# A two-layer graph attention kernel: the opening in another order, first weights in halves, and both deviations of a group ahead of its sums

## The chip, the cores and the metric

The kernel runs on one core of a Trainium2 chip. The time is the device time of one execution in microseconds, as a median over several executions. The profile is one further execution of the same program; its times count from the start of its span.

## The reference

There are N = 4096 nodes with D = 128 features, and a dense 4096 x 4096 int32 adjacency matrix with about two entries per row. Two attention layers, each with a residual and a layer norm:

```python
# layer 0
h = feat @ W.T + b;  logits = (h @ w1 + b1)[:, None] + (h @ w2 + b2)[None, :]
coefs = softmax(leaky_relu(logits, 0.01) + where(adj > 0, 0, -1e9), axis=-1)
x = layernorm(x + coefs @ x)
# layer 1
h = x @ W1;  e = leaky_relu((h @ a1)[:, None] + (h @ a2)[None, :], 0.2)
att = softmax(where(adj > 0, e, -1e12), axis=1)
out = layernorm(x + elu(att @ h))
```

## The kernel before, in words

The exponential of a leaky sum splits into a maximum of two products, so the unnormalised coefficient of column node j and row node i is factor_b(j) · mask(j, i) · max(r(i), factor_t(j)). factor_b goes into the values (`values[:, jt, :]`, 32 tiles of 128 nodes, column 0 holding factor_b itself, which gives the softmax's denominator), and VectorE makes the rest in one operation per tile (`make_weights`, L771): a 128 x 1024 tile of weights from the row factors `r_rows`, the column of factor_t and the mask's bytes. TensorE multiplies values by weights (`products`, L1006): two blocks of 512 columns, each of which is two records in the trace, so a tile has four records.

The rows i are worked in four groups of 1024 per layer. A layer and a group are a segment (0 to 7), with 32 tiles each. Weights lie in a ring of four places; a new tile waits until TensorE is done with the one four before. The segments with layer 0 also read the adjacency: a chunk is 512 rows by 512 columns, 1 MB, in two halves; there are 64 chunks (`load_chunk` on the SP queue, three slots). For chunk n, ScalarE makes the mask in two halves (`make_mask(n)`, L481), TensorE turns four 128 x 128 pieces (`turn_mask(n)`, L942), and ScalarE stores them (`store_mask(n)`, L489). A step is four tiles of a group and needs two chunks; the mask of layer 0 stays in SBUF and serves layer 1. In the first step TensorE turns chunk 2 + jt after tile jt; later it turns one after every second tile. ScalarE's order is written out: `for n in range(2, CHUNKS)`: store n, make n + 2, and further work hung on certain n, such as `store_r0` at n = 12.

Ahead of segment 0 lies the opening. TensorE turns features of two blocks and scores them, VectorE scores the six others (L678) and takes the extremes of all scores (L686, L688). TensorE turns the extremes (L961), adds the biases' share (L963, L965), VectorE takes the maximum (L691), makes a diagonal (L695), and TensorE spreads it (L967): the bound of the exponents. VectorE makes of it the arguments of the first row factors (L707, two halves of 512, against two products L959 and L968), ScalarE the factors (L497, L498), their exponentials (L502) and the values' column (L504). VectorE makes the first eight tiles of values (`make_value`, L715), GpSimd the other 24 (L402) and then the sum of x (L410 to L418). The row factors of groups 1 to 3 of layer 0 are made in `make_r_args` (VectorE, L727), then `store_r0` (ScalarE: exponential L511, copy L513, store), with TensorE's turn L974 between the two (`turn_r0`, behind tile 17 of segment 0).

While a segment runs, the group before it is finished, in two blocks e of 512 rows: TensorE turns the aggregate (L1025), VectorE adds it to the residual and takes the moments (`add_rows`, L785 to L815, at tile 7 and tile 13), GpSimd makes the deviation's reciprocal (`make_rstd`, L428), VectorE the shift (`shift_rows`, L819, at tile 10 and tile 16), ScalarE normalises (`normalise`, L553), GpSimd adds the rows into `x1_sum` (`sum_rows`, L438, four operations), and VectorE scores them for layer 1 (`score_rows`, L828, at tile 17 and tile 23). GpSimd's queue goes deviation, sums, deviation, sums. The sums are waited for by the reload of the residual's buffers (`load_resid`, ScalarE's queue) and by the mean of layer 1's values near the end of segment 4.

## Time and profile before

| | |
|---|---|
| median of 3 runs | 530.42 us (530.26 to 530.65) |
| profiled execution | 530.68 us, its span 528.9 us |
| TensorE busy | 499.9 us (95%) |
| VectorE busy | 424.0 us (80%) |
| ScalarE busy | 234.3 us (44%) |
| GpSimd busy | 120.5 us (23%) |
| mean granted TensorE clock | 0.989 |

A busy share is an average over stretches with different limits. What counts here is where TensorE has a gap, or where its records take longer than in other places, and which engine ended the gap. A timeline row gives the start, the time (of one instruction, or of a run of equal ones) and, in brackets, the idle time of that engine ahead of it and what ended it. Ends of matmul records are modelled, so starts are the safer thing to subtract.

### The profile page before, as it was taken

The numbers are of one execution on the slowest core, as the hardware profiler recorded it, in microseconds if no ns is written. First come the engines' busy times: TensorE is split into PE (matmuls) and PEld (weight loads), VectorE is DVE, ScalarE is ACT, GpSimd is POOL, SyncE is SP. The second block draws the span as 40 slices with busy tenths as digits, with TensorE's granted clock in tenths as the row PEclk, the third lists the DMA queues.
The fourth block names the chain that finished last, engine by engine and source line by source line (L and its number), as shares of the span: only waits on it lengthen the run. The fifth ranks groups of instructions, "written<-read, shape, count | busy, mean of one in ns | idle before, by whom it ended". The sixth has DMA issues, their size and how long they took to land.

```text
span 528.9 us, 4946 instructions
## 1 busy us (share of the span) xinstructions
PE 499.9 (95%) x1437; PEld 243.2 (46%) x1437; DVE 424.0 (80%) x863; ACT 234.3 (44%) x418; POOL 120.5 (23%) x100
## 2 busy tenths in 40 slices
PE   6699799999999999999999989999999999999990
PEld 5354445544445445454444434444444444444440
DVE  4679856697967979679797999899988999699322
ACT  3776636767766677666763104022102111013133
POOL 0399950012200123000320133012201130031111
PEclk9999989999999999999999999999999999999996
DMA  8999759888988889888731000100020011001100
GB/s 299 387 386 366 244 192 328 279 276 295 308 275 296 275 283 306 286 288 265 253 130 40 1 20 21 40 1 23 18 79 1 3 37 40 2 0 40 40 20 22
DMA packets 43977, 85.43 MB, mean 162 GB/s; under 512 B 3049, under 2 KB 3374, under 8 KB 43950
## 3 DMA queue, kind: packets, MB, share of 16 engines
q1 hardware_dynamic: 39504, 76.56, 42.5%
q10 hardware_dynamic: 4446, 8.56, 4.6%
q8 instruction: 12, 0.20, 0.2%
q14 instruction: 15, 0.12, 0.1%
HBM read 80.87 MB, written 4.23 MB: 161 GB/s over the span
## 4 chain that ended last, share of the span: by engine, by line
PE 83%; DVE 8%; ACT 3%; POOL 2%; issue 2%; DMA 1%; ACTq 0%; POOLq 0%; DVEq 0%
PE acc L1006 75%; PE turned L942 5%; DVE weights L771 4%; ACT mask L481 2%; PE misc L1037 1%; POOL x_sum L438 1%; DVE mask_t L678 1%; DVE agg L828 1%; ACT rows L553 1%; DMA mask_t<-in_L_gnn_b_dram 1%; PE misc L1025 1%; POOL rstd L428 1%; DVE rows L785 0%; DVE rows L793 0%; PE acc L968 0%
## 5 line engine op out<-in xcount | busy, mean ns | idle before, releaser
L1006 PE MATMUL acc<-weights,values 128*128 128x512 f32 x752 | 341.9, 599 | 6.9 <-DVE weights L771 6.9
L771 DVE SCALAR_TENSOR_TENSOR weights<-r_rows,factor_t,mask_t 128x1024 f32<-128x1024 f32 x188 | 239.9, 1307 | 45.3 <-PE acc L1006 41.7
L1006 PEld LDWEIGHTS acc<-weights,values 128*128 128x128 f32 x752 | 137.8, 192 | 154.0 <-issue 139.9
L481 ACT ACTIVATE mask<-adj_in 128x1024 fp8e4<-128x1024 int32 x128 | 127.9, 1048 | 3.5 <-DMA adj_in<-in_adj_dram 3.4
L1006 PE MATMUL acc<-mask_t,values 128*128 128x512 f32 x272 | 119.0, 592 | 0.0
L771 DVE SCALAR_TENSOR_TENSOR mask_t<-r_rows,factor_t,mask_t 128x1024 f32<-128x1024 f32 x68 | 88.5, 1351 | 4.2 <-PE acc L1006 4.2
L1006 PEld LDWEIGHTS acc<-mask_t,values 128*128 128x128 f32 x272 | 51.4, 190 | 63.1 <-issue 59.8
L489 ACT ACTIVATE mask_t<-turned 128x512 f32<-128x512 f32 x64 | 38.2, 597 | 82.4 <-PE turned L942 81.2
L428 POOL TENSOR_TENSOR rstd<-variance,half_neg 128x4 f32<-128x4 f32 x16 | 27.0, 1685 | 180.8 <-DVE variance L815 180.8
L942 PEld LDWEIGHTS turned<-ident,mask 128*128 128x128 f32 x256 | 33.1, 145 | 34.5 <-issue 34.2
L553 ACT ACTIVATE adj_in<-adj_in,shift_n,rstd 128x128 f32<-128x128 f32 x32 | 13.2, 482 | 78.0 <-DVE shift_n L819 78.0
L443 POOL TENSOR_TENSOR adj_in<-adj_in 128x512 f32<-128x512 f32 x8 | 14.7, 1843 | 122.6 <-ACT adj_in L648 122.6
L438 POOL TENSOR_TENSOR x_sum<-x_sum,rows 128x128 f32<-128x128 f32 x31 | 26.0, 840 | 63.2 <-ACT rows L553 61.4
L402 POOL TENSOR_SCALAR values<-mask_t,factor_b 128x127 f32<-128x127 f32 x24 | 35.2, 1478 | 20.2 <-ACT values L504 20.2
L942 PE MATMUL turned<-ident,mask 128*128 128x128 f32 x256 | 39.6, 280 | 0.0
L547 ACT ACTIVATE agg<-acc 128x512 f32<-128x512 f32 x16 | 9.5, 594 | 59.3 <-PE acc L1006 44.4
L553 ACT ACTIVATE rows<-rows,shift_n,rstd 128x128 f32<-128x128 f32 x32 | 13.1, 482 | 12.1 <-DVE shift_n L819 12.1
L828 DVE SCALAR_TENSOR_TENSOR agg<-rows,u_rows 128x128 f32<-128x128 f32 x64 | 17.2, 322 | 0.3
L648 ACT ACTIVATE adj_in<-adj_in,recip 128x128 f32<-128x128 f32 x32 | 10.2, 390 | 14.0 <-DVE recip L857 14.0
L843 DVE TENSOR_SCALAR empty<-misc 128x2 f32<-128x2 f32 x16 | 1.8, 153 | 17.0 <-PE misc L1037 17.0
L819 DVE SCALAR_TENSOR_TENSOR shift_n<-mean_twice,rstd 128x4 f32<-128x4 f32 x16 | 2.5, 158 | 10.8 <-POOL rstd L428 10.8
L567 ACT ACTIVATE factor_r<-score,bound_t 128x4 f32<-128x4 f32 x8 | 2.3, 288 | 19.9 <-DVE agg L828 19.9
(132 smaller groups left out, 207.8 us busy)
## 6 DMA issues: line engine op xcount, KB each, us to landing
adj_in<-in_adj_dram SPq DMA_DIRECT2D x128, 512.0 KB, 4.3
mask_t<-in_L_gnn_inlayer_dram SPq DMA_DIRECT2D x8, 256.0 KB, 5.1
mask_t<-in_x_dram SPq DMA_DIRECT2D x4, 512.0 KB, 10.2
r_rows<-r_dram ACTq DMA_DIRECT2D x4, 512.0 KB, 4.2
rows<-in_x_dram ACTq DMA_DIRECT2D x8, 256.0 KB, 3.6
x_dram<-rows ACTq DMA_DIRECT2D x8, 256.0 KB, 3.4
adj_in<-x_dram SPq DMA_DIRECT2D x8, 256.0 KB, 2.6
out_dram<-adj_in ACTq DMA_DIRECT2D x8, 256.0 KB, 2.0
```

Of the source, the lines that this page charges most:

```text
L402: G.tensor_scalar(values[:, t, 1:D], x_in[:, t, 1:D], x_in[:, t, 0:1], factor_b[0][:, t:t + 1], ALU.subtract, ALU.mult).then_inc(values_by ...
L428: G.tensor_tensor(rstd[:, :], variance[:, :], half_neg[:, :], ALU.pow).then_inc(rstd_made, 1)
L438: G.tensor_tensor(x1_sum[:, :], x1_sum[:, :], rows[e % 2][:, s, :], ALU.add).then_inc(sum_added, 1)
L443: G.tensor_tensor(relu_pos[f % 2], relu_pos[f % 2], flat(rows1[f % 2][:, :, :]), ALU.add).then_inc(resid_added, 1)
L481: A.activation(mask[:, n % 2, h * 2 * BLOCK:(h + 1) * 2 * BLOCK], flat(adj_in[:, n % SLOTS, 2 * h:2 * h + 2, :]), ACT.Relu, scale=BIG, sat ...
L489: A.activation(mask_t[:, g, q, u * BLOCK:(u + 1) * BLOCK], turned[n % 2][:, :], ACT.Copy).then_inc(mask_stored, 1)
L553: ins = A.activation(tiles[:, s, :], tiles[:, s, :], ACT.Identity, bias=shift_n[:, s:s + 1], scale=rstd[:, s:s + 1])
L648: ins = A.activation(relu_pos[par][:, piece], raw[par][:, piece], ACT.Relu, scale=recip[:, s:s + 1])
L771: V.scalar_tensor_tensor(place_of(n), r_rows[:, seg % 2, :], factor_t[layer][:, jt:jt + 1], mask_bytes(g, q, k, 0, GROUP), ALU.max, ALU.mu ...
L828: ins = V.scalar_tensor_tensor(agg[:, s * D:(s + 1) * D], rows[e % 2][:, s, :], 1.0, u1_rows[:, k, :], ALU.mult, ALU.mult, accum_out=score ...
L942: ins = turn(turned[n % 2][:, k * P:(k + 1) * P], words[:, k, :], ident[:, :])
L1006: ins = mm(acc[seg % 2][b][:, :], values[:, jt, :], place_of(n)[:, b * BLOCK:(b + 1) * BLOCK], start=jt == 0, stop=jt == TILES - 1)
```

## The change

- Opening: `b_wide` is made by VectorE early, TensorE does the two bias products ahead of the extremes' turn, and turns chunk 0 before it waits for the diagonal. ScalarE copies factor_b into the values ahead of the two exponentials of the row factors.
- First weights: the four tiles of step 0 in segment 0 are made as halves of 512 rows (`make_first`), first the four tiles' first halves, then their second halves; TensorE multiplies in that order (`first_products`), and turns chunks 2 to 5 behind the second halves.
- Row factors of groups 1 to 3: their exponential is issued at n = 11 (`make_r0`), behind the mask of chunk 13; the copy and store stay at n = 12.
- GpSimd: for the blocks of layer 0, two at a time, both deviations, then both blocks' sums.

```diff
--- before.py
+++ after.py
@@ -229,6 +229,7 @@
         mask_made = sem("mask_made")
         mask_turned = sem("mask_turned")
         mask_stored = sem("mask_stored")
+        first_ready = sem("first_ready")
         weights_ready = sem("weights_ready")
         products_done = sem("products_done")
         agg_kept = sem("agg_kept")
@@ -442,10 +443,12 @@
                 pool.wait_ge(relu_pos_made, f + 1)
                 G.tensor_tensor(relu_pos[f % 2], relu_pos[f % 2], flat(rows1[f % 2][:, :, :]), ALU.add).then_inc(resid_added, 1)
 
-            for e in range(BLOCKS):
+            for e in range(0, BLOCKS, 2):
                 make_rstd(e)
+                make_rstd(e + 1)
                 sum_rows(e)
-                if e == BLOCKS - 3:
+                sum_rows(e + 1)
+                if e == BLOCKS - 4:
                     pool.wait_ge(mask_made, 2 * CHUNKS)
                     G.memset(ones1, 1.0).then_inc(ones1_made, 1)
             for e in range(BLOCKS, ALL):
@@ -496,19 +499,21 @@
             k0 = 1.0 - SLOPE[0]
             A.activation(factor_b[0][:, :], score0[:, :, 1], ACT.Exp, bias=bound_n[0][:, :]).then_inc(factors_made, 1)
             A.activation(factor_t[0][:, :], score0[:, :, 1], ACT.Exp, scale=-k0, bias=bound_t[0][:, :]).then_inc(factors_made, 1)
+            act.wait_ge(factors_made, 1)
+            A.activation(values[:, :, 0], factor_b[0][:, :], ACT.Copy).then_inc(factors_made, 1)
             for h in range(2):
                 act.wait_ge(first_r_args_made, h + 1)
                 half = r_rows[:, 0, h * BLOCK:(h + 1) * BLOCK]
                 A.activation(half, half, ACT.Exp, scale=k0).then_inc(r_first_ready, 1)
-            act.wait_ge(factors_made, 1)
-            A.activation(values[:, :, 0], factor_b[0][:, :], ACT.Copy).then_inc(factors_made, 1)
             store_mask(1)
             make_mask(2)
             make_mask(3)
 
-            def store_r0():
+            def make_r0():
                 act.wait_ge(r_args_made, 1)
                 A.activation(factor_r0, factor_r0, ACT.Exp, scale=k0).then_inc(r_factors_made, 1)
+
+            def store_r0():
                 act.wait_ge(r_turned, 1)
                 A.activation(r_tiles, misc[1][0:TILES, 0:P], ACT.Copy).then_inc(r_tiles_kept, 1)
                 act.wait_ge(r_tiles_kept, 1)
@@ -594,6 +599,8 @@
                 if n + 2 < CHUNKS:
                     make_mask(n + 2)
                 g, at = divmod(n, 2 * BLOCKS)
+                if n == 11:
+                    make_r0()
                 if n == 12:
                     store_r0()
                 if n == 10:
@@ -669,6 +676,7 @@
             dve.wait_ge(vec_kept, 1)
             for k in range(2):
                 V.tensor_copy(w_wide[:, k * P:(k + 1) * P], w_cols[:, k:k + 1].to_broadcast([P, P])).then_inc(w_wide_made, 1)
+            V.tensor_copy(b_wide, w_cols[:, 2:3].to_broadcast([P, P])).then_inc(b_wide_made, 1)
             dve.wait_ge(u_rows_done, 1)
             V.tensor_copy(u0_rows, misc[0][:, 0:2 * P]).then_inc(u_rows_kept, 1)
             dve.wait_ge(u_rows_kept, 1)
@@ -686,7 +694,6 @@
             V.reduce_max(extremes[:, 0:1], score0[:, :, 1], AX.X)
             dve.wait_ge(negated_made, 1)
             V.reduce_max(extremes[:, 1:2], negated, AX.X).then_inc(extremes_made, 1)
-            V.tensor_copy(b_wide, w_cols[:, 2:3].to_broadcast([P, P])).then_inc(b_wide_made, 1)
             dve.wait_ge(ext_turned, 1)
             V.reduce_max(ext_row[:, :], misc[1][0:2, 256:256 + P], AX.X).then_inc(ext_row_made, 1)
             V.reduce_sum(shift[:, :], misc[1][:, 404:406], AX.X).then_inc(shift_made, 1)
@@ -756,9 +763,7 @@
                 n = seg * TILES + jt
                 q, k = divmod(jt, K)
                 if jt == 0:
-                    if seg == 0:
-                        dve.wait_ge(r_first_ready, 2)
-                    else:
+                    if seg > 0:
                         dve.wait_ge(r_loaded[seg % 2], 16 * ((seg + seg % 2) // 2))
                     if seg > GROUPS:
                         dve.wait_ge(weights_ready, seg * TILES)
@@ -770,6 +775,15 @@
                     dve.wait_ge(products_done, done_with(tile_before(n)))
                 V.scalar_tensor_tensor(place_of(n), r_rows[:, seg % 2, :], factor_t[layer][:, jt:jt + 1],
                                        mask_bytes(g, q, k, 0, GROUP), ALU.max, ALU.mult).then_inc(weights_ready, 1)
+
+            def make_first(jt, h):
+
+                if jt == 0:
+                    dve.wait_ge(r_first_ready, h + 1)
+                    dve.wait_ge(mask_stored, h + 1)
+                ins = V.scalar_tensor_tensor(place_of(jt)[:, h * BLOCK:(h + 1) * BLOCK], r_rows[:, 0, h * BLOCK:(h + 1) * BLOCK],
+                                             factor_t[0][:, jt:jt + 1], mask_bytes(0, 0, jt, h * BLOCK, BLOCK), ALU.max, ALU.mult)
+                ins.then_inc((first_ready, weights_ready)[h], 1)
 
             def add_rows(e):
 
@@ -866,9 +880,15 @@
 
             for t in range(3):
                 make_value(t)
+            for h in range(2):
+                for jt in range(K):
+                    make_first(jt, h)
+                    if h == 0 and jt == 0:
+                        make_value(3)
             for jt in range(TILES):
-                make_weights(0, jt)
-                if jt + 3 < VECTOR_VALUES:
+                if jt >= K:
+                    make_weights(0, jt)
+                if 3 < jt + 3 < VECTOR_VALUES:
                     make_value(jt + 3)
                 if jt in (5, 7, 9, 11, 13, 15):
                     score_first(BY_VECTOR[(jt - 5) // 2])
@@ -957,16 +977,16 @@
             score_features(0)
             score_features(1)
             mm(acc[1][0][:, :], u1_wide, feat_t[:, 0:BLOCK], start=True, stop=True).then_inc(s1_rows_done, 1)
-            pe.wait_ge(extremes_made, 1)
-            turn(misc[1][0:2, 256:256 + P], extremes[:, :], ident[:, :])
             pe.wait_ge(b_wide_made, 1)
             mm(misc[1][:, 404:406], b_wide, w_cols[:, 0:2], start=True, stop=False)
             pe.wait_ge(biases_loaded, 16 * 2)
-            mm(misc[1][:, 404:406], ones[0:1, :], b_two, start=False, stop=True).then_inc(ext_turned, 1)
+            mm(misc[1][:, 404:406], ones[0:1, :], b_two, start=False, stop=True)
+            pe.wait_ge(extremes_made, 1)
+            turn(misc[1][0:2, 256:256 + P], extremes[:, :], ident[:, :]).then_inc(ext_turned, 1)
+            turn_mask(0)
             pe.wait_ge(ext_diag_made, 1)
             mm(misc[1][:, 400:402], ones[0:2, :], ext_diag[:, :], start=True, stop=True).then_inc(bound_done, 1)
             mm(acc[1][1][:, :], u1_wide, feat_t[:, BLOCK:2 * BLOCK], start=True, stop=True).then_inc(s1_rows_done, 1)
-            turn_mask(0)
             turn_mask(1)
 
             def turn_r0():
@@ -990,6 +1010,14 @@
                 pe.wait_ge(x_summed, 1)
                 pe.wait_ge(u1_kept, 1)
                 mm(misc[0][:, 256:256 + D], ones, x_sum, start=True, stop=True).then_inc(mean_done, 1)
+
+            def first_products(jt, h):
+                if h == 0:
+                    pe.wait_ge(values_ready, jt + 1)
+                pe.wait_ge((first_ready, weights_ready)[h], jt + 1)
+                ins = mm(acc[0][h][:, :], values[:, jt, :], place_of(jt)[:, h * BLOCK:(h + 1) * BLOCK], start=jt == 0, stop=False)
+                if h == 1:
+                    ins.then_inc(products_done, 1)
 
             def products(seg, jt, blocks):
                 n = seg * TILES + jt
@@ -1048,9 +1076,14 @@
                 pe.wait_ge(sum_wide_kept, 1)
                 mm(misc[0][:, D:2 * D], sum_wide, project[:, 0:D], start=True, stop=True).then_inc(mean_done, 1)
 
+            for jt in range(K):
+                first_products(jt, 0)
             for seg in range(LAST):
                 for jt in range(TILES):
-                    products(seg, jt, (0, 1))
+                    if seg == 0 and jt < K:
+                        first_products(jt, 1)
+                    else:
+                        products(seg, jt, (0, 1))
                     step = seg * BLOCKS + jt // K
                     if seg < GROUPS:
                         if step == 0:
```

## Rows read from the trace of the kernel before

**Rows 1.** The profile's page, part 4: the chain that ended last, by engine.

```profile
PE 83%; DVE 8%; ACT 3%; POOL 2%; issue 2%; DMA 1%; ACTq 0%; POOLq 0%; DVEq 0%
```

**Rows 2.** Timeline, opening: start, us, engine, line, op, shape, count, idle before with releaser.

```profile
7.86 0.42 DVE L673 COPY mask_t<-misc 128x256 f32<-128x256 f32 x1 [1.77 <-PE misc L954]
...
11.74 2.06 PE L959 MATMUL acc<-mask_t 128*128 128x512 f32 x2
...
14.08 0.37 PE L961 MATMUL misc<-ident,extremes 128*2 128x128 f32 x1 [0.29 <-DVE extremes L688]
...
14.73 0.58 PE L965 MATMUL misc<-mask_t 1*128 1x2 f32 x2
...
15.85 1.06 ACT L481 ACTIVATE mask<-adj_in 128x1024 fp8e4<-128x1024 int32 x1 [0.31 <-DMA adj_in<-in_adj_dram]
...
18.76 0.81 DVE L707 TENSOR_SCALAR r_rows<-acc,bound_r,spread 128x512 f32<-128x512 f32 x1 [0.62 <-PE acc L968]
...
21.84 0.91 DVE L715 TENSOR_SCALAR values<-mask_t,factor_b 128x127 f32<-128x127 f32 x3 [2.27 <-ACT values L504]
```

**Rows 3.** Chain of waits in order of time, first layer's start: start, us, what.

```profile
24.09 3.75 PE acc L1006 x4
...
27.84 0.85 PE turned L942 x4
...
28.70 1.92 PE acc L1006 x4
...
35.37 3.44 PE acc L1006 x8
```

**Rows 4.** Timeline, ScalarE, the mask of chunk 5, both halves.

```profile
31.60 2.00 ACT L481 ACTIVATE mask<-adj_in 128x1024 fp8e4<-128x1024 int32 x2
```

**Rows 5.** Windows: busy us (instructions) of PE, PEld, DVE, ACT, POOL; PEclk, DMA share, GB/s.

```profile
14.00:30.00 16.00, 11.44 (x28) 6.79 (x29) 9.66 (x23) 9.83 (x16) 8.09 (x7) 1.00 1.05 387
```

**Rows 6.** Timeline at chunk 13 and the first turn of the row factors.

```profile
53.90 0.30 DVE L727 TENSOR_SCALAR mask_t<-mask_t,bound_r,spread 128x32 f32<-128x32 f32 x1
...
59.86 1.99 ACT L481 ACTIVATE mask<-adj_in 128x1024 fp8e4<-128x1024 int32 x2
...
63.70 2.28 DVE L771 SCALAR_TENSOR_TENSOR weights<-r_rows,factor_t,mask_t 128x1024 f32<-128x1024 f32 x1
...
65.62 0.22 ACT L511 ACTIVATE mask_t<-mask_t 128x32 f32<-128x32 f32 x1
...
65.89 0.29 PE L974 MATMUL misc<-ident,mask_t 128*32 128x128 f32 x1 [2.69 <-ACT mask_t L511]
```

**Rows 7.** Chain of waits, the eight passes behind that stall.

```profile
66.18 5.18 PE acc L1006 x8
```

**Rows 8.** Windows, two of those microseconds, columns as in rows 5.

```profile
68.00:70.00 2.00, 2.00 (x4) 0.80 (x3) 0.73 (x1) 0.00 (x0) 1.84 (x3) 0.52 0.60 221
```

**Rows 9.** Timeline, GpSimd, VectorE and TensorE in the second segment, columns as rows 2.

```profile
124.99 1.52 POOL L438 TENSOR_TENSOR x_sum<-x_sum,rows 128x128 f32<-128x128 f32 x3
...
126.47 1.01 POOL L428 TENSOR_TENSOR rstd<-variance,half_neg 128x4 f32<-128x4 f32 x1
...
127.52 0.16 DVE L819 SCALAR_TENSOR_TENSOR shift_n<-mean_twice,rstd 128x4 f32<-128x4 f32 x1 [2.76 <-POOL rstd L428]
...
130.83 0.60 PE L942 MATMUL turned<-ident,mask 128*128 128x128 f32 x4
...
131.95 3.70 PE L1006 MATMUL acc<-weights,values 128*128 128x512 f32 x8 [0.52 <-DVE weights L771]
...
135.57 4.17 POOL L438 TENSOR_TENSOR x_sum<-x_sum,rows 128x128 f32<-128x128 f32 x4 [8.09 <-ACT rows L553]
```

**Rows 10.** Timeline, VectorE and TensorE in the fifth segment.

```profile
294.36 1.13 DVE L785 SCALAR_TENSOR_TENSOR rows<-mean_row,empty,rows 128x128 f32<-128x128 f32 x4
...
306.15 1.60 DVE L785 SCALAR_TENSOR_TENSOR rows<-mean_row,empty,rows 128x128 f32<-128x128 f32 x4
...
311.92 8.42 PE L1006 MATMUL acc<-weights,values 128*128 128x512 f32 x19 [1.57 <-DVE weights L771]
```

## The prediction

> **What bounds the kernel now.** I read the chain that ended last first. TensorE holds 83% of it [rows 1]. So this kernel's time is TensorE's own work plus the moments when TensorE has nothing to do, and only those moments can be gained. The chain in order of time and TensorE's timeline then show four places where it stands still or runs slowly, and the change touches all four.
>
> The first is the opening. TensorE's first product starts at 24.09, and four records of 512 columns take 3.75 us, 0.94 each, where eight take 3.44 later, 0.43 each [rows 3]. The four turns behind them take 0.85 [rows 3], where four later ones take 0.60 with the last one's tail [rows 9]; I reckon 0.43 for four at the high level, half of 0.85. That is the 1.2 GHz level against 2.4 GHz. The granted clock of this stretch reads 1.00 all the same [rows 5], so here I go by the durations. The low level ends near 28.9, 4.8 us after the first product.
>
> The second is the turn of layer 0's row factors. It waits 2.69 us for ScalarE's exponential, which stands behind the whole of chunk 14's mask [rows 6]. The wait costs more than itself: the next eight records take 5.18 us in place of 3.44 [rows 7], at a granted clock of 0.52, the lower level [rows 8].
>
> The third occurs three times, once each in segments 1 to 3. VectorE waits 2.76 us for the odd block's deviation, since GpSimd makes four sums ahead of it [rows 9]. VectorE's lead does not cover this, and TensorE then waits 0.52 by the record. By starts it is more: the four turns begun at 130.83 issue in 0.43, the product could start at 131.26 and starts at 131.95, so 0.69 is lost. The two alike ones lose 0.77 and 0.76 by the same count.
>
> The fourth is segment 4, where VectorE is late by its own load and TensorE waits 1.57 [rows 10].
>
> **The opening, step by step.** The bias products move ahead of the turn of the extremes. The spread of b moves to where VectorE stands idle 1.77 us [rows 2], so it costs nothing; without that cover it would cost a few tenths. The two bias products now issue behind the first score product, whose two records start at 11.74 and take 2.06 [rows 2]: from 13.5 on, and they need twice the distance of 14.25 to 14.73, about 1.0, so until 14.5. Then comes the turn, 0.37, done near 14.85. Before, the chain from the turn at 14.08 ended with the last bias record at 14.73 + 0.58 = 15.31 [rows 2]. I take 0.5 us off the bound, and all behind it moves by that.
>
> Chunk 0's turns (0.86 at the low level) now lie between 14.75 and 15.6, while VectorE makes the diagonal (ready 15.6), so they cover each other. Were they late, each turn would delay the bound by 0.21. VectorE's second row argument, 18.76 + 0.81 before [rows 2], ends at 19.07. ScalarE is in chunk 1's mask until 15.85 + 1.06 = 16.91 [rows 2]. It then stores chunk 0 and makes the factors at once, where it used to stand waiting for the turns. Its copy of the factors ends near 18.1, so VectorE's first three values, 0.83 before the next operation where the row says 0.91 [rows 2], end at 19.85 rather than 22.67.
>
> The first weights are halves. The trace has no such form; the row argument over 512 columns at 0.81 [rows 2] bounds it above, half of a full weights operation (1.25 to 1.3) bounds it below at 0.63, and I take 0.7. So TensorE starts at 20.55, 3.5 us earlier. Eight halves cost VectorE 5.6 against 4.9, and they supply a half every 0.7 where TensorE at the low level uses one in 1.87, so TensorE is not starved.
>
> What is late next is the ordering. TensorE makes all four first halves before the second half of tile 0 and the turn of chunk 2. That is ten records ahead of that turn instead of four. With 4.8 us at 0.94 and the rest at 0.43, the ten take 4.8 + 2.1 = 6.9 and the turn 0.45. It ends at 27.9, against 28.70 [rows 3]. So 3.5 us have become 0.8. Behind this turn ScalarE does store, mask, store, mask, and its fourth item, chunk 5's mask, ended at 31.60 + 2.00 = 33.60 [rows 4], 4.9 behind the turn. TensorE's remaining work up to the turn of chunk 5 used to be 6.2 us there, and is now only 3.4. So a **new wait** comes up: chunk 5 is ready at 32.8, its turn takes 0.45, and tile 4 starts at 33.3. Before it was 35.37 [rows 3]. The opening brings 2.1 us. Bounds: if the low level lasted twice as long (4.8 more), 2.4 of that would be lost and the gain would be nothing; the best case is set by the transfers. Chunk 1's second half was there at 15.85 [rows 2]; to chunk 5's end there are 5.77 MB more, which at 387 GB/s [rows 5] take 14.9, so 30.8; mask and turn then allow tile 4 at 32.3, a gain of 3.1. The waits at chunks 4 and 5 are each about 1 us, shorter than 1.57, after which TensorE's records stay fast.
>
> **The row factors.** Their exponential moves behind chunk 13's mask, which ended at 61.85 [rows 6] and now ends 2.1 us earlier, as all does. The arguments were made at 54.2 [rows 6]. TensorE reached its turn near 63.2, so 1.1 us of cover remain; without it the wait would come back. The exponential lasts 0.22. What stays behind in ScalarE's queue, the copy and its store to memory, starts no later than before, and no DMA moves. The gain is 2.69 and 5.18 − 3.44 = 1.74, which with the lead-in is 4.5 us. Next late could be VectorE, slowed to 2.28 per tile beside GpSimd's additions [rows 6] where TensorE takes 1.72 to 2.16, but it has a lead: tile 21's weights were done at 65.98 [rows 6], and TensorE without the stall would want them at 63.2 + 0.1 + three tiles of 1.72 + one turn of 0.43 = 68.9. Four more tiles at 0.34 each lose 1.4 of that 2.9. I cost it at nothing, and at 2 us at most.
>
> **The deviations.** The odd block's deviation needs that block's moments and the even block's normalisation, both there when the sums used to start. It passes one copy and three additions, 1.52 for the three [rows 9], so about 2.1 us go. One deviation takes 1.01 while VectorE waits [rows 9]. The wait has another now, the sums behind it, whose only readers are a reload that ScalarE issues after the odd block's normalisation and the mean at the end of segment 4. VectorE's weights come 2.1 earlier, 1.4 ahead of TensorE's need. The sums then run beside VectorE, 4.17 for four instead of about 0.5 each [rows 9], and cost it something: four operations took 1.60 instead of 1.13 beside such sums [rows 10], so some 0.12 each, 0.5 in all. The stall goes whole: 0.69 + 0.77 + 0.76 = 2.2 us. In segment 4 the even sums leave the way to the moments (0.5 gained) but fall on the weights behind them; I take 0.4, between −0.3 and 0.6.
>
> The page "SBUF — State Buffer" of the Trainium skill (Who interferes with whom) says that a VectorE instruction with two SBUF inputs and a GpSimd one that reads SBUF lock each other out for the whole instruction. By that the moved sums would stop VectorE for all of their time and the sum would be 5.7 us in place of 9.2. Four sums in 4.17 beside a working VectorE agree that GpSimd loses; VectorE's 1.60 for 1.13 says that it loses less than the whole.
>
> **Sum.** 2.1 + 4.5 + 2.2 + 0.4 = 9.2 us. The profiled execution took 530.68, the median 530.42, 0.26 apart; 530.68 − 9.2 = 521.5, and against the median 521.2.
>
> **Rivals.**
> (a) TensorE's clock rises early, since it stands still for 1.5 us ahead of its first product, no longer 4. Then the transfers set tile 4: gain 3.1 for 2.1, 520.2. Against it, records stayed at the low level through the busy stretch from 11.74 (2.06 for two). Chance 0.15.
> (b) The sums lock VectorE out: 4 × 0.5 = 2.0 us per group less 1.4 of lead leaves a stall of 0.6 where 0.7 was; three groups give 0.4 instead of 2.2, and segment 4 loses 1.3 instead of gaining 0.4: 524.7. The 2.28 of rows 6 speaks for it, the 1.60 of rows 10 against. Chance 0.1.
> (c) VectorE, without TensorE's pause, falls behind in tiles 20 to 25: up to 2 us of the 4.5 come back, 523.2. Chance 0.12.
> (d) The deviations' move does nothing, since the normalisation was what came last: 523.4. Against it, GpSimd goes from sum to deviation without a break, 124.99 to 126.47 [rows 9]. Chance 0.04.
> (e) Slower: with waits between the first tiles TensorE stays at 1.2 GHz, as it did up to 28.9. Each tile costs 4 × 0.51 more and each turn 0.43. With all 16 records of tiles 0 to 3 and four turns so, tile 4 would start at 20.55 + 15.0 + 3.4 = 39.0, 3.6 late; through tile 7 it is 3.6 + 8.2 + 0.9 = 12.7 late, less the other 7.1 is 5.6 slower, 536.0. It decides from the end of tile 5 on, where 3.6 + 4.1 + 0.4 passes 7.1 by the 1 us that can be told. Chance 0.02.
>
> **How the numbers follow.** The forecast has 0.57 and gives 521.2. The range 519.5 to 524.7 takes (a) to (d) with the bounds of the opening and leaves out some 0.15. A difference under 0.2%, about 1.1 us and what a measurement of this kernel can tell, counts as none. Same, 0.02, needs most gains to fail at once; slower, 0.02, is (e).
>
> **What would show it.** First product at about 20.5; ten slow-then-fast records ahead of chunk 2's turn near 27.9; TensorE waiting for ScalarE's mask ahead of chunk 5's turn; tile 4 near 33.3. No wait at the row factors' turn and no granted clock near 0.5 behind it. VectorE's wait for the odd deviation near 0.6, none of TensorE's in segments 1 to 3. I am wrong if the wait at the factors stays or if TensorE waits for weights in the groups.

## The result, and the profile after

The changed kernel takes 521.80 us (median of 4, 520.73 to 522.86) against 530.53 for the kernel before on the same chip: ratio 0.9835, 95% interval 0.9817 to 0.9854, or 8.7 us. The forecast was 521.2 with a range of 519.5 to 524.7. The profiled execution took 522.56, its span is 520.8 (before 528.9).

The chain by engine on the page, which answers to [rows 1], has more TensorE, less VectorE, ScalarE and GpSimd, and DMA at 2% for 1%:

```profile
PE 88%; DVE 6%; DMA 2%; ACT 1%; issue 1%; POOL 0%; ACTq 0%; POOLq 0%; DVEq 0%
```

The timeline of the opening answers to [rows 2, 4]:

```profile
14.03 0.37 PE L985 MATMUL misc<-ident,extremes 128*2 128x128 f32 x1 [2.28 <-DVE extremes L696]
...
17.59 1.06 PE L962 MATMUL turned<-ident,mask 128*128 128x128 f32 x4
...
20.21 4.59 PE L1018 MATMUL acc<-weights,values 128*128 128x512 f32 x10 [1.57 <-DVE weights L784]
...
24.64 0.60 PE L962 MATMUL turned<-ident,mask 128*128 128x128 f32 x4
...
28.96 1.06 ACT L484 ACTIVATE mask<-adj_in 128x1024 fp8e4<-128x1024 int32 x1 [0.71 <-DMA adj_in<-in_adj_dram]
...
30.31 1.06 ACT L484 ACTIVATE mask<-adj_in 128x1024 fp8e4<-128x1024 int32 x1 [0.30 <-DMA adj_in<-in_adj_dram]
...
31.42 0.66 PE L962 MATMUL turned<-ident,mask 128*128 128x128 f32 x4 [2.09 <-ACT mask L484]
...
31.91 5.30 PE L1034 MATMUL acc<-weights,values 128*128 128x512 f32 x8
```

The turn of the extremes is the last thing of its step now and starts as soon as VectorE is done (14.03). The first product starts at 20.21, 3.9 us earlier. Its ten records take 4.43 us up to the turn at 24.64: 0.44 each, the high level at once. The four turns at 17.59 were still slow, 1.06 where the later four take 0.60. Chunk 2's turn is thus three microseconds ahead of the forecast, and it is transfers that come last: ScalarE waits 0.71 and then 0.30 for chunk 5's halves, its mask is done at 31.37, and TensorE has waited 2.09. Tile 4 starts at 31.91. Then the price: eight records in 5.13 us by the chain, where the next eight take 3.44 (in place of [rows 3]):

```profile
32.08 5.13 PE acc L1034 x8
...
37.65 3.44 PE acc L1034 x8
```

The windows of that time, columns as in [rows 5], show what it was. The granted clock rises ahead of the first product (0.79 on average from 18 to 20) and goes to 0.50 behind tile 4's start:

```profile
18.00:20.00 2.00, 0.65 (x4) 0.24 (x2) 2.00 (x6) 1.35 (x4) 0.00 (x0) 0.79 1.06 385
...
31.40:33.00 1.60, 1.58 (x6) 0.88 (x7) 1.60 (x9) 1.40 (x2) 1.60 (x2) 0.85 1.06 388
33.00:35.00 2.00, 2.00 (x4) 0.94 (x3) 2.00 (x5) 1.54 (x2) 2.00 (x1) 0.50 1.06 389
35.00:37.00 2.00, 2.00 (x4) 0.75 (x4) 1.82 (x7) 1.06 (x1) 2.00 (x3) 0.77 1.04 376
```

So TensorE fell to 1.2 GHz behind a wait of 2.09 us, and lost 1.7 us (5.13 for 3.44).

The row factors, in place of [rows 6 to 8]. The exponential stands behind chunk 13's mask, the turn comes 1.06 us after it is done, and eight records go by in 3.60 with their tail:

```profile
60.16 0.22 ACT L514 ACTIVATE mask_t<-mask_t 128x32 f32<-128x32 f32 x1
...
61.44 0.27 PE L994 MATMUL misc<-ident,mask_t 128*32 128x128 f32 x1
...
61.55 3.60 PE L1034 MATMUL acc<-weights,values 128*128 128x512 f32 x8
```

The deviations, in place of [rows 9]. GpSimd makes the odd one before the sums, VectorE waits 0.90 instead of 2.76, and TensorE's turns and products follow on one another, 121.19 + 3.43 = 124.62:

```profile
117.81 1.60 POOL L429 TENSOR_TENSOR rstd<-variance,half_neg 128x4 f32<-128x4 f32 x1 [12.90 <-ACT rows L558]
...
119.44 0.23 DVE L833 SCALAR_TENSOR_TENSOR shift_n<-mean_twice,rstd 128x4 f32<-128x4 f32 x1 [0.90 <-POOL rstd L429]
...
119.73 2.80 POOL L439 TENSOR_TENSOR x_sum<-x_sum,rows 128x128 f32<-128x128 f32 x3
...
121.19 3.60 PE L1034 MATMUL acc<-weights,values 128*128 128x512 f32 x8
...
124.62 0.60 PE L962 MATMUL turned<-ident,mask 128*128 128x128 f32 x4
```

Segment 4, in place of [rows 10], where the forecast expected a gain:

```profile
287.08 1.12 DVE L807 SCALAR_TENSOR_TENSOR rows<-misc,recip,rows 128x127 f32<-128x127 f32 x4 [0.37 <-DVE recip L803]
...
302.71 7.13 PE L1034 MATMUL acc<-weights,values 128*128 128x512 f32 x16 [0.94 <-DVE weights L776]
...
303.50 4.26 POOL L439 TENSOR_TENSOR x_sum<-x_sum,rows 128x128 f32<-128x128 f32 x4
...
310.35 14.86 PE L1034 MATMUL acc<-weights,values 128*128 128x512 f32 x34 [0.51 <-DVE weights L776]
```

One stall of TensorE has become two, 0.94 and 0.51 by the record. VectorE also pauses 0.37 us at 287.08, ahead of an operation that had no such pause before.

### The profile page after: what moved, and what is told of

The parts are those of the page before. It is cut to its first block, busy times and chain, and to the rows that moved or that the text cites. A ratio compares the mean times of both kernels' runs of the same rounds, so it can differ in the third digit from the quotient of the medians.

```text
span 520.8 us, 4951 instructions
## 1 busy us (share of the span) xinstructions
PE 494.4 (95%) x1437; PEld 239.6 (46%) x1437; DVE 429.4 (82%) x867; ACT 235.0 (45%) x418; POOL 127.7 (25%) x100
## 4 chain that ended last, share of the span: by engine, by line
PE 88%; DVE 6%; DMA 2%; ACT 1%; issue 1%; POOL 0%; ACTq 0%; POOLq 0%; DVEq 0%
PE acc L1034 79%; PE turned L962 5%; DVE weights L776 3%; DMA adj_in<-in_adj_dram 2%; PE misc L1065 1%; DVE mask_t L686 1%; ACT mask L484 1%; PE misc L1053 1%; DMA mask_t<-in_L_gnn_b_dram 1%; DVE rows L807 0%; DVE agg L842 0%; DVE rows L799 0%; PE acc L989 0%; DVE stats L816 0%; ACT adj_in L558 0%
## 5 line engine op out<-in xcount | busy, mean ns | idle before, releaser
L1034 PE MATMUL acc<-weights,values 128*128 128x512 f32 x736 | 332.3, 596 | 1.5 <-DVE weights L776 1.5
L776 DVE SCALAR_TENSOR_TENSOR weights<-r_rows,factor_t,mask_t 128x1024 f32<-128x1024 f32 x184 | 237.0, 1320 | 38.6 <-PE acc L1034 35.7
L1034 PEld LDWEIGHTS acc<-weights,values 128*128 128x128 f32 x736 | 134.3, 191 | 145.2 <-issue 135.8
L429 POOL TENSOR_TENSOR rstd<-variance,half_neg 128x4 f32<-128x4 f32 x16 | 28.7, 1794 | 218.5 <-DVE variance L829 179.9
L962 PEld LDWEIGHTS turned<-ident,mask 128*128 128x128 f32 x256 | 32.5, 143 | 36.9 <-issue 32.3
L403 POOL TENSOR_SCALAR values<-mask_t,factor_b 128x127 f32<-128x127 f32 x24 | 39.1, 1642 | 19.3 <-DMA mask_t<-in_x_dram 19.3
L842 DVE SCALAR_TENSOR_TENSOR agg<-rows,u_rows 128x128 f32<-128x128 f32 x64 | 19.9, 363 | 0.3
L415 POOL TENSOR_TENSOR mask_t<-mask_t 128x512 f32<-128x512 f32 x6 | 12.9, 2144 | 0.7
L572 ACT ACTIVATE factor_r<-score,bound_t 128x4 f32<-128x4 f32 x8 | 2.3, 289 | 20.2 <-DVE agg L842 20.2
```

The lines of the kernel that those rows point to most:

```text
L403: G.tensor_scalar(values[:, t, 1:D], x_in[:, t, 1:D], x_in[:, t, 0:1], factor_b[0][:, t:t + 1], ALU.subtract, ALU.mult).then_inc(values_by ...
L415: G.tensor_tensor(x_parts, x_parts, lanes[:, 2 * k + u], ALU.add).then_inc(x_sum_step, 1)
L429: G.tensor_tensor(rstd[:, :], variance[:, :], half_neg[:, :], ALU.pow).then_inc(rstd_made, 1)
L776: V.scalar_tensor_tensor(place_of(n), r_rows[:, seg % 2, :], factor_t[layer][:, jt:jt + 1], mask_bytes(g, q, k, 0, GROUP), ALU.max, ALU.mu ...
L842: ins = V.scalar_tensor_tensor(agg[:, s * D:(s + 1) * D], rows[e % 2][:, s, :], 1.0, u1_rows[:, k, :], ALU.mult, ALU.mult, accum_out=score ...
L962: ins = turn(turned[n % 2][:, k * P:(k + 1) * P], words[:, k, :], ident[:, :])
```

## The experiments

Each was timed beside the kernel before. The median of the kernel before was 530.54 beside e1 to e4, 529.91 beside e5 to e8 and 530.32 beside e10 to e13, each group on a chip of its own.

**The parts, one at a time.** Each kernel is the kernel before with one part of the diff and nothing else.

> Only the opening of the change (order and halves); row factors and deviations as before. My reading of the changed kernel's trace: tile 4 starts at 32.1 for 35.4 (3.3 us won), then TensorE falls to 1.2 GHz for eight records (1.7 us lost) where it waited over 2 us for chunk 5. So 1.6 us faster where the clock falls, 3.3 where it does not: 527.2 to 528.9. The forecast's theory (low level up to 4.8 us behind the first product, ScalarE's masks late) says 2.1: 528.4. If the parts help one another (the opening's 3 us only show because the later stall is gone), it is under 1: 529.5 or more.

Measured: 528.53 (528.21 to 529.78), ratio 0.9966 (0.9954 to 0.9979), 2.0 us. The trace shows another course than that of the changed kernel. The first product comes behind a pause of 1.94 us. Its first two records are fast (20.54, 21.05, 21.48 are the starts), the next four take 0.83 to 0.93 each, and the rest are fast again:

```profile
20.54 6.29 PE L1015 MATMUL acc<-weights,values 128*128 128x512 f32 x10 [1.94 <-DVE weights L781]
26.66 0.60 PE L959 MATMUL turned<-ident,mask 128*128 128x128 f32 x4
...
32.22 0.66 PE L959 MATMUL turned<-ident,mask 128*128 128x128 f32 x4 [0.86 <-ACT mask L482]
32.71 3.60 PE L1031 MATMUL acc<-weights,values 128*128 128x512 f32 x8
...
63.40 0.28 PE L991 MATMUL misc<-ident,mask_t 128*32 128x128 f32 x1 [2.69 <-ACT mask_t L512]
63.52 3.65 PE L1031 MATMUL acc<-weights,values 128*128 128x512 f32 x8
```

The windows, columns as in [rows 5], show the clock high at first, low and high again:

```profile
20.00:22.00 2.00, 1.46 (x3) 0.77 (x4) 2.00 (x5) 2.00 (x3) 0.59 (x1) 0.87 1.05 386
22.00:24.00 2.00, 2.00 (x3) 0.68 (x2) 2.00 (x4) 1.10 (x3) 2.00 (x1) 0.50 1.05 386
24.00:26.00 2.00, 2.00 (x5) 0.91 (x4) 2.00 (x5) 1.02 (x1) 2.00 (x1) 0.77 1.06 388
```

Ten records take 6.12 against 4.3 at the high level, so 1.8 us are lost here and none behind tile 4. TensorE waits 0.86 us ahead of chunk 5's turn, and for ScalarE. That wait and its cause are the forecast's. The slow records are not a level left over from before the pause, as the forecast has it, but a fall behind it.

The last two rows show something else. The wait for the row factors is still in this kernel, as long as before (2.69), yet the eight records behind it are fast, 3.49 from the first to the turn at 67.01, where they took 5.18 before [rows 7]. In the profiled executions e1 gains 3.6 of span (528.9 to 525.3). To within 0.2 that is 2.5 at tile 4 and 1.6 because the clock did not fall at the factors, less 0.7 for two pauses of VectorE told of below. The 1.6 is not the opening's doing as far as any run shows, and the median of 2.0 does not separate it.

> Only the row factors' exponential at n = 11. Theory: the wait of 2.69 us and the eight slow records behind it go, 4.5 us, 525.9. Rival: VectorE, beside GpSimd's sum of x, takes the place of the stall in tiles 20 to 25 and gives up to 2 us back, 527.9, and TensorE's records there have idle time ended by VectorE.

Measured: 526.05 (525.13 to 526.59), ratio 0.9916 (0.9902 to 0.9929), 4.5 us. No idle time of TensorE over 0.12 us is left between the first products and the second segment's stall. VectorE's weights run at 2.2 us a tile for five tiles there, beside GpSimd's sums of x, and TensorE waits for none of them: the lead held. The rival falls. In this trace tile 4 starts at 34.20, 1.0 earlier than in that of the kernel before (35.20), though the opening is the same code: the clock took another course there. A difference of 1 us between two profiled openings can therefore be the clock alone. From tile 4 on the two traces differ by 4.6, the factors' share.

> Only the deviations ahead of the sums. Theory after reading the trace: three stalls of 0.7 go (2.2 us) and segment 4 loses 0.4 (a second stall of 0.8 ended by VectorE, the first 0.35 shorter): 1.8 us, 528.6. The forecast had 2.6: 527.8. Rival (sums lock VectorE out for all their time): 0, 530.4.

Measured: 527.93 (526.81 to 528.91), ratio 0.9953 (0.9938 to 0.9967), 2.6 us, the forecast's number and not that of my later reading. Comparing the starts of the mask's turns in both traces, the distance grows by 0.78, 0.94 and 0.93 over the three stalls, 2.65 in all. I had counted only the idle time ahead of the products and not the smaller delay that comes just before it. Segment 4 then costs 0.1.

Alone the three parts bring 2.0 + 4.5 + 2.6 = 9.1 us, together 8.7, so within the scatter they add up.

**Segment 4.**

> The changed kernel with the old order, sums of block 6 ahead of the deviation of block 7, in segment 4 alone. Theory: the sums beside VectorE's weights and scores cost the second stall; with them back ahead, one stall of about 1.7 in place of 1.4 + 0.8, 0.4 us faster than the changed kernel, about 521.4 in the mean. Rival: the second stall comes from somewhere else (VectorE's load of scores), then it stays and the time is 0.4 slower instead.

```diff
             for e in range(0, BLOCKS, 2):
                 make_rstd(e)
-                make_rstd(e + 1)
-                sum_rows(e)
+                if e < BLOCKS - 2:
+                    make_rstd(e + 1)
+                    sum_rows(e)
+                else:
+                    sum_rows(e)
+                    make_rstd(e + 1)
                 sum_rows(e + 1)
```

Measured: 521.88 (520.75 to 522.35), ratio 0.9836 (0.9820 to 0.9851): no difference. TensorE has one stall again:

```profile
302.36 10.14 PE L1038 MATMUL acc<-weights,values 128*128 128x512 f32 x23 [1.62 <-DVE weights L780]
```

By starts it is 2.06, against 1.37 + 0.77 = 2.14 in the changed kernel. So the second stall does come from the sums, but the first shrinks by as much, and the order is worth 0.08 us there. The 0.4 that segment 4 lost came from elsewhere: 1.72 and 2.06 are the same old order of GpSimd, without and with the opening of the change. The 0.34 between them is the pause of VectorE, 0.37 to 0.39 us long. It shows in VectorE's timeline of all seven kernels with halves (the changed kernel, its repeat, e1, e4, e6, e7, e8), and in none of the seven with whole first weights.

**The opening.**

> The changed kernel with whole first weights (1024 rows) and TensorE's old order of the first products; the rest of the opening kept. Theory: chunk 5's transfer sets tile 4, at about 32.1 either way, and halves bring nothing: within 0.5 us of the changed kernel, first product near 20.7 for 20.2. Rival: halves are what let TensorE reach the high level early; without them the low level lasts some us more and tile 4 starts after 33: 1 us or more slower.

```diff
-            for h in range(2):
-                for jt in range(K):
-                    make_first(jt, h)
...
             for jt in range(TILES):
-                if jt >= K:
-                    make_weights(0, jt)
+                make_weights(0, jt)
...
-            for jt in range(K):
-                first_products(jt, 0)
```

Measured: 520.58 (520.52 to 520.92), ratio 0.9816 (0.9795 to 0.9837).

```profile
21.55 3.55 PE L1030 MATMUL acc<-weights,values 128*128 128x512 f32 x4 [2.88 <-DVE weights L778]
24.89 0.75 PE L958 MATMUL turned<-ident,mask 128*128 128x128 f32 x4
...
31.51 0.62 PE L958 MATMUL turned<-ident,mask 128*128 128x128 f32 x4
31.96 3.60 PE L1030 MATMUL acc<-weights,values 128*128 128x512 f32 x8
```

```profile
20.00:22.00 2.00, 0.45 (x1) 0.30 (x2) 1.88 (x3) 1.89 (x3) 0.98 (x1) 0.94 1.05 384
22.00:24.00 2.00, 2.00 (x3) 0.68 (x2) 2.00 (x3) 1.48 (x2) 2.00 (x3) 0.50 1.06 389
24.00:26.00 2.00, 2.00 (x8) 1.09 (x7) 2.00 (x4) 0.95 (x2) 2.00 (x2) 0.71 1.04 384
```

The first product comes 1.3 us later than with halves and mostly at the low level, yet tile 4 starts at 31.96, where the changed kernel has 31.91 with eight slow records still ahead. TensorE has no wait here between 21.55 and tile 4, so its own work sets that start, while the changed kernel waits 0.42 and 2.09 in the same stretch. What it gained at the first product it lost waiting. The second fence, windows with the columns of [rows 5], shows that the granted clock was still high while TensorE paused, fell just behind the pause (0.94 from 20 to 22, then 0.50) and rose again before 26.

> The changed kernel with the order of the opening as before, but halves kept. Theory: the order, not the halves, moves the start; first product near 22.7 for 20.2, behind a pause of TensorE of 2 to 3 us, so at the low level again for some us, turn of chunk 2 near 29, tile 4 near 34.5 behind ScalarE's mask of chunk 5: 2 us slower than the changed kernel's faster runs, about 523. Rival (transfers set all): tile 4 still at 32.1, no difference.

Measured: 524.83 (524.64 to 525.65), ratio 0.990 (0.988 to 0.992).

```profile
23.48 6.23 PE L1018 MATMUL acc<-weights,values 128*128 128x512 f32 x10 [3.13 <-DVE weights L784]
29.54 0.60 PE L962 MATMUL turned<-ident,mask 128*128 128x128 f32 x4
...
35.10 0.66 PE L962 MATMUL turned<-ident,mask 128*128 128x128 f32 x4 [0.86 <-ACT mask L484]
```

With halves but the old order chunk 5's turn is at 35.10, so tile 4 starts at 35.6, no earlier than before the change [rows 3]. All of the opening's gain is the order's: chunk 0 turned early, the biases out of the way, ScalarE's copy first. The halves bring nothing. The size was 3, not 2 (524.83 here, 521.98 in e6 on the same chip and 521.80 of the changed kernel). The gain over the kernel before is 529.91 − 524.83 = 5.1, where the factors and the deviations alone gave 4.5 + 2.6 = 7.1, so halves with the old order look like a loss of about 2 us. No kernel with both other parts, the old order and whole weights was run, so this rests on the parts adding up.

> The changed kernel with the third load of x behind chunk 5 and the fourth behind chunk 7. Theory: tile 4 waits for chunk 5's transfer, and 0.5 MB less ahead of it at 387 GB/s is 1.35 us: tile 4 at 30.7, TensorE's wait ahead of it under 1 us, no fall to 1.2 GHz behind it; 1.4 us faster than the fast runs and 3.1 than the slower ones, 519.5 in all runs. Rival (ScalarE's masks are the bound, as forecast): no change, wait stays over 2 us.

```diff
                 load_chunk(n)
-                if n == 4:
+                if n == 5:
                     load_x(2)
-                if n == 6:
+                if n == 7:
                     load_x(3)
```

Measured: 521.98 (519.69 to 522.94), ratio 0.9833 (0.9809 to 0.9856): no difference in the median. The profiled execution has the slow first records (ten take 6.12, chunk 2's turn at 26.71) and a wait for ScalarE of 0.86 at 32.26, so transfers were not the bound in it. This execution speaks for the rival, that ScalarE's masks are the bound. It says nothing on executions in which the first records are fast and transfers come last.

> Whole first weights, third load of x behind chunk 5 and fourth behind chunk 7. With halves the same move brought nothing in the trace, since TensorE was at the low level and ScalarE's masks set tile 4. Theory: with whole weights the turn of chunk 2 comes 1.7 us earlier, so transfers set tile 4 (31.96) and it moves to about 31.0, 1 us faster than whole first weights. Rival (ScalarE is the bound here too): tile 4 at 31.9, same time.

Measured: 521.66 (521.11 to 522.58), ratio 0.9838 (0.9824 to 0.9853). Tile 4 starts at 33.02, since the low level lasted longer in this execution (chunk 2's turns at 25.23 were still slow, 1.06 against 0.60). The expected 31.0 did not come.

> The changed kernel with two extra products without use (four records, 1.7 us) on TensorE behind tile 3's second half, inside the wait for chunk 5. Theory: the wait stays, but TensorE is not idle in it, so the clock stays high and eight records take 3.44 instead of 5.13: times at 520.8 in all runs, the scatter of 2 us gone. Rival: the fall of the clock has nothing to do with the wait: same two levels of time as before, plus nothing or up to 1.7 us.

```diff
                         first_products(jt, 1)
+                        if jt == K - 1:
+                            for _ in range(2):
+                                mm(misc[0][:, :], u1_wide, feat_t[:, 0:BLOCK], start=True, stop=True)
```

Measured: 522.81 (520.96 to 523.72), ratio 0.9852 (0.9827 to 0.9878). The scatter is as wide as before. The profiled execution was again one with slow first records, whose wait is under the filler's length: chunk 5's turn moves to 33.13. So it cost 0.8 us of that execution and did not test what it was for: whether the wait is what lets the clock fall stays untested.

> The changed kernel itself, on the same chip as the next three, as their yardstick. Whole first weights gave 520.58 (520.52 to 520.92) on another chip than the changed kernel's 521.80. Theory: they are faster by 0.5 to 1 us, so 521.5 or more here beside 520.5 for the next two; rival: chips differ and this one comes out at 520.6 too.

Measured: 522.52 (521.13 to 523.28), ratio 0.985 (0.9831 to 0.9869). In its trace the same program takes another course. The first records are slow at once (starts at 20.42, 21.40, 22.25, 23.11) and fast from 23.7 on:

```profile
20.42 6.01 PE L1018 MATMUL acc<-weights,values 128*128 128x512 f32 x10 [1.57 <-DVE weights L784]
26.27 0.60 PE L962 MATMUL turned<-ident,mask 128*128 128x128 f32 x4
...
31.82 0.66 PE L962 MATMUL turned<-ident,mask 128*128 128x128 f32 x4 [0.86 <-ACT mask L484]
32.32 3.60 PE L1034 MATMUL acc<-weights,values 128*128 128x512 f32 x8
```

Tile 4 starts 0.4 us later than in the first profile, and nothing is slow behind it. The spans are 519.5 and 520.8.

> Whole first weights, with one product without use (two records, 1.7 us) on TensorE behind chunk 1's turn, in its pause ahead of the first product. Theory: the pause is what leaves the clock at the low level; filled, TensorE is at 2.4 GHz with its first product, four records take 1.9 for 3.4 us, the turn of chunk 2 ends 1.5 earlier, but tile 4 still waits for chunk 5's transfer: no more than 0.5 us faster, or a wait over 2 us and a fall of the clock, 1.2 us slower. Rival: first records at 0.85 us as before, nothing changes.

Measured: 520.62 (520.09 to 521.31), ratio 0.9817 (0.9803 to 0.9831).

```profile
18.78 1.02 PE L987 MATMUL misc<-mask_t 128*128 128x512 f32 x2
21.84 3.57 PE L1031 MATMUL acc<-weights,values 128*128 128x512 f32 x4 [2.03 <-DVE weights L778]
...
32.23 3.60 PE L1031 MATMUL acc<-weights,values 128*128 128x512 f32 x8
```

The filler took 1.02 for two records with its tail: the clock was already high at 18.8. For that reason it was too short, a pause of 2.03 us stayed, and the first product was slow again. The pause was not filled; what is shown is that the clock was up before it and down behind it.

> Whole first weights, with four small copies more on VectorE in its idle time of the opening (they write a tile that nobody reads). In the kernels with halves VectorE has four instructions more and pauses 0.37 to 0.39 us behind the reciprocal in segment 4, where the kernels without have no such pause and TensorE's stall there is 0.34 shorter. Theory (the pause depends on where in VectorE's instruction stream an operation lies): the pause comes back at the same operation, TensorE's two stalls are 1.37 and 0.77, 0.35 us slower than whole first weights. Rival (the pause belongs to the halves or the timing of the opening): stalls stay 1.04 and 0.77.

Measured: 521.44 (520.60 to 522.48), ratio 0.9833 (0.9817 to 0.9849). The pause behind the reciprocal did not come back; TensorE's first stall is 1.15, the second 0.77. Four more instructions on VectorE alone do not make it. The halves also change which instructions VectorE has and TensorE's order, so its cause stays open. The kernels with halves have a second such pause in the last block: from the last projection's start to the span's end they take 13.8 to 13.9 us, the seven with whole weights 13.5. In timelines of the last microseconds, first the changed kernel, then that with whole weights:

```profile
512.92 0.69 DVE L877 SCALAR_TENSOR_TENSOR adj_in<-adj_in 128x512 f32<-128x512 f32 x1 [3.18 <-POOL adj_in L444]
```

```profile
510.95 0.69 DVE L879 SCALAR_TENSOR_TENSOR adj_in<-adj_in 128x512 f32<-128x512 f32 x1 [2.83 <-POOL adj_in L444]
```

GpSimd's addition ahead of it takes 1.26 in both, and VectorE's idle time is 3.18 in one and 2.83 in the other. The two pauses make 0.7 us. The medians are 521.80 and 522.52 with halves, 520.58 and 520.62 (with the filler) whole, the last of each pair on one chip, so 1.2 and 1.9 apart: the pauses are more than half of the one and less than half of the other. The intervals of the pair on one chip, 0.9831 to 0.9869 and 0.9803 to 0.9831, just touch, and that of e5, 0.9795 to 0.9837, covers the changed kernel's 0.9835. The two other kernels with whole weights took 521.44 (e11) and 521.66 (e10), in between. So a gain of whole weights is likely and not settled. The kernel with the change but whole first weights is the one to keep: its code is shorter, and no run shows it slower.

## Why the prediction held, and where it did not

- **The factors** (term 4.5). Measured alone 4.5. Mechanism and size were right: the wait went, and so did the slow records behind it. VectorE's lead was enough. That the slow records belong to the wait is borne out in the traces of the kernel before and of e3 and not in that of e1, where they are missing behind the same wait; so 1.7 of the 4.5 is what this wait can cost and not always does.
- **The deviations** (term 2.2 for three stalls). Over the stalls 2.65 went, since I subtracted only the gap ahead of the product. The mechanism was right; rival (b), sums that lock VectorE out, would have left 0.4 of the 2.2 and cost 1.3 in segment 4, and rival (d) nothing of either. The Trainium skill's rule on page "SBUF — State Buffer" (Who interferes with whom) is borne out in kind only: GpSimd's three additions take 2.80 beside VectorE for 1.52 alone, and VectorE still had its weights ready.
- **Segment 4** (term 0.4). It failed in sign. Less delay ahead of the moments and more behind them cancel to a loss of 0.1, within the bounds of −0.3 and 0.6, and the opening's halves bring a pause of 0.34 into the same place, which nothing in the trace of before announced.
- **The opening** (term 2.1). Alone 2.0, close to the term partly by luck: the steps missed in part, and the trace of e1 has 1.6 from the clock at the factors in it. The start of the first product was right to 0.35 us (20.2 to 20.8 over the traces with halves and the new order, forecast 20.55; the turn of the extremes was done at 14.40 for 14.85). The step that failed is how long TensorE stays at the low level behind its first product, which I put at 4.8 us: ten records took 5.9 to 6.1 us against 4.3 at the high level in the traces of e1, e4, e6, e7, e8 and the repeat, so 3.1 to 3.6 us of low level (twice what is lost), and none of it in the changed kernel's first profile. Nor is that level one that TensorE brings along: in e1, e4 and e6 the first two or three records are fast (in e7 part of one), and the clock falls behind a pause of 1.8 to 3.1 us. Where some of the first records are slow (new order) chunk 2's turn is at 26.3 to 26.9, and ScalarE's masks set tile 4, as forecast, at 32.3 to 32.8 rather than 33.3 (33.6 in e8, with its filler). Where they are all fast, transfers set it, as rival (a) said, at 31.9, but (a) left out what follows: behind the wait of 2.09 us the clock fell, and 1.7 of the 3.3 us went. I had taken waits up to 1.57 as harmless, and this one was longer. That the wait is the cause is an inference from where the fall comes; the wait of 2.69 in e1 had none behind it.
- **The tail.** The last block took 0.34 more, unforeseen. In all, for the profiled execution: 3.3 − 1.7 + 4.6 + 2.65 − 0.4 − 0.34 = 8.1, and 528.9 − 520.8 = 8.1.

The total of 8.7 against 9.2 is therefore closer than its terms deserve: too little for the deviations' stalls and for the start, too much for segment 4, the clock behind chunk 5 and the tail. The chances as written add up to 1.02.

## What to carry to other kernels

Where a busy engine waits once for a small operation, look at what that operation stands behind in its queue: moving one 0.22 us exponential past one mask was worth 4.5 us, more than half of it all, and 1.7 of that was the clock in the profile of before (in e1 the same wait cost no clock). Starting the first product earlier is worth only what the next resource in line (here masks on ScalarE, then transfers) can follow; reckon that one before cutting work into halves. And where stalls are subtracted, compare starts of the same instruction in both traces rather than idle times.

## What the runs showed of the hardware that was not expected

- TensorE's clock in the opening takes different courses under the same program. The profiles of the changed kernel and of its repeat show two: all first records at the high level and a fall to 0.50 behind chunk 5's wait (span 520.8), or first records at the low level up to 23.7 and no fall later (519.5). Kernels with the same opening (e1, e4, e6) show a third: two or three fast records behind a pause of 1.8 to 2.0 us, then slow ones, then fast ones. Which one comes was not steered by any experiment.
- A pause of nearly the same length is followed by a fall in one execution and not in another. Behind 2.69 us at the factors the clock fell in the kernel before and (2.70) in e3, and not in e1. Waits of 1.57 ahead of the first product in the changed kernel and of 0.86 ahead of chunk 5 in e1, e4, e6, e7 and the repeat had none behind them.
- The course of the clock may be part of what spreads the changed kernel's runs over 2.1 us. Against its being all of it: over whole executions the mean granted clock was 0.980 at a span of 520.8 in one of the changed kernel's and in one of the repeat's, but 0.991 at 521.1 and 0.989 at 518.9 in two others.
- The granted clock reads 1.00 from 14 to 18 us in several traces whose records are at the low level, and 0.50 in the changed kernel's for the same stretch of work. Durations of records are the safer sign in the opening.
- VectorE pauses of 0.35 to 0.39 us appear in kernels with halves 270 us and 490 us behind the place that differs, and in none of the others. Their cause is open.
